# Sign pass with relu on ScalarE, three first weight tiles in buffers of their own, later roots and newly placed hooks in a four-layer transformer kernel

**Profiler page.** How to read it: one execution, slowest core, us unless ns; L and a number is a source line. 1 busy time by engine, 2 the same in 40 slices (tenths; PEclk the granted TensorE clock), 3 DMA queues, 4 the chain that set the end, 5 groups by cost and what they waited for, 6 DMA issues and landing times.

```text
span 1107.7 us, 18030 instructions
## 1 busy us (share of the span) xinstructions
PE 988.8 (89%) x6408; PEld 750.1 (68%) x6408; DVE 730.7 (66%) x1635; ACT 582.0 (53%) x1129; POOL 409.5 (37%) x521
## 2 busy tenths in 40 slices
PE   3799868999988998789999786799999899999998
PEld 2466537788877887665665575566645588888887
DVE  6477765747866657688887766876676365445444
ACT  3788853454534554236667442265565645555553
POOL 5524403445404445523213035423211144444442
PEclk9999988999999999889999988899999999999999
DMA  7956814455430478955431256734620244556553
GB/s 182 243 112 131 165 41 125 139 170 157 157 110 1 118 173 187 171 94 126 120 67 42 77 106 147 155 90 71 134 53 25 50 144 142 161 140 185 158 156 106
DMA packets 82067, 136.54 MB, mean 123 GB/s; under 512 B 11565, under 2 KB 40518, under 8 KB 79546
## 3 DMA queue, kind: packets, MB, share of 16 engines
q1 hardware_dynamic: 71034, 101.93, 31.8%
q0 software_dynamic: 10944, 33.45, 18.0%
HBM read 113.41 MB, written 22.97 MB: 123 GB/s over the span
## 4 chain that ended last, share of the span: by engine, by line
PE 65%; DVE 17%; ACT 5%; issue 4%; POOL 4%; DMA 4%; SPq 1%; DVEq 0%; ACTq 0%; POOLq 0%
PE psum L619 40%; PE psum L912 7%; PE psum L879 6%; PE psum L888 5%; ACT probs L1061 2%; DMA ff_w<-weights_out 2%; PE psum L838 1%; DVE nmx L1374 1%; DVE nmx L1375 1%; DVE nmx L1377 1%; POOL keys L1124 1%; PE psum L720 1%; DVE probs L1468 1%; DVE stat L1614 1%; PE psum L822 1%
## 5 line engine op out<-in xcount | busy, mean ns | idle before, releaser
L619 PE MATMUL psum<-ff_xh,ff_wh 128*128 128x512 f32 x424 | 173.2, 408 | 19.3 <-POOL ff_wl L1939 12.8
L1063 ACT ACTIVATE probs<-psum 128x512 f32<-128x512 f32 x256 | 144.4, 597 | 75.9 <-PE psum L879 72.2
L879 PE MATMUL psum<-queries,keys 128*128 128x512 f32 x384 | 156.3, 436 | 15.5 <-ACT probs L1061 7.9
L619 PE MATMUL psum<-ff_xh,ff_wl 128*128 128x512 f32 x392 | 155.8, 397 | 0.0
L1939 POOL TENSOR_TENSOR ff_wl<-ff_raw,ff_wh 128x512 fp32r<-128x512 f32 x92 | 119.3, 1297 | 97.8 <-ACT ff_wh L1891 97.8
L619 PE MATMUL psum<-ff_wh,ff_hh 128*128 128x256 f32 x456 | 129.9, 289 | 4.0 <-DVE ff_hl L1994 3.8
L888 PE MATMUL psum<-keys,queries 128*128 128x512 f32 x256 | 117.2, 471 | 17.6 <-DVE nmx L1375 7.7
L619 PE MATMUL psum<-ff_wh,ff_hl 128*128 128x256 f32 x456 | 129.5, 288 | 0.0
L1984 DVE TENSOR_TENSOR psum<-ff_s,psum 128x512 f32<-128x512 f32 x98 | 68.2, 696 | 89.4 <-PE psum L619 88.4
L1944 POOL TENSOR_TENSOR ff_wl<-ff_raw,ff_wh 128x256 fp32r<-128x256 f32 x92 | 69.7, 758 | 120.8 <-ACT ff_wh L1898 120.8
L912 PE MATMUL psum<-probs,values 128*32 128x256 f32 x1664 | 110.5, 388 | 2.7 <-DVE probs L1468 2.6
(11 more groups left out here) (270 smaller groups left out, 2169.7 us busy)
## 6 DMA issues: line engine op xcount, KB each, us to landing
ff_w<-weights_out SPq DMA_DIRECT2D x94, 256.0 KB
ff_raw<-in_ff SPq DMA_DIRECT2D x92, 256.0 KB, 4.1
ff_raw<-in_ff SPq DMA_DIRECT2D x106, 128.0 KB, 2.1
keys_out<-keys_turned SPq DMA_DIRECT2D x24, 512.0 KB, 3.7
keys<-keys_out POOLq DMA_DIRECT2D x48, 256.0 KB, 5.1
queries_out<-queries_turned SPq DMA_DIRECT2D x24, 256.0 KB, 5.2
keys<-keys_out POOLq DMA_DIRECT2D x48, 128.0 KB, 5.5
queries<-queries_out POOLq DMA_DIRECT2D x32, 192.0 KB, 3.9
```

What stands on the lines that cost most here:

```text
L619: last = eng.matmul(dst, lhs[i](k), rhs[j](k), start=start and n == 0, stop=stop and n == groups * len(pairs) - 1, skip_group_check=True)
L879: then(eng.matmul(dst, kst[buf(c)][:, pair, kt * P:(kt + 1) * P], qst[buf(c)][:, :, pair, :], start=True, stop=True, skip_group_check=True ...
L1063: ins = eng.activation(dst, src, ACT.Exp, scale=SCALE)
```

**Old kernel.**

| what | value |
| --- | --- |
| median of three runs | 1108.98 us (1107.75 to 1110.89) |
| profiled execution, time | 1109.59 us |
| profiled execution, span | 1107.7 us |
| mean granted TensorE clock | 0.966 |
| TensorE matmul busy | 988.8 us (89%) |
| VectorE busy | 730.7 us (66%) |
| ScalarE busy | 582.0 us (53%) |
| GpSimd busy | 409.5 us (37%) |

**Task.**

```python
x = x + tanh(g_xattn[0]) * L0_xattn(layernorm(x), ctx, ...)   # 16 heads, layer norm of the result
x = x + tanh(g_ffn[0])   * L0_ffn(layernorm(x), ...)          # 8 experts, top 2, and a shared one
x = x + tanh(g_xattn[1]) * L1_xattn(layernorm(x), ctx, mask)  # one head over the memory
x = x + tanh(g_ffn[1])   * L1_ffn(layernorm(x), ...)          # 8 experts, top 2, and a shared one
x = x + tanh(g_xattn[2]) * L2_xattn(layernorm(x), ctx, ...)   # 16 heads, int8 rounding of tokens and weights
x = x + tanh(g_ffn[2])   * L2_ffn(layernorm(x), ...)
x = x + tanh(g_xattn[3]) * L3_xattn(layernorm(x), ctx, ...)   # 16 heads, image and text keys
x = x + tanh(g_ffn[3])   * L3_ffn(layernorm(x), ...)          # 16 experts, top 6, and a shared one

# a routed feed-forward, x of [tokens, D]
combine = top_k(softmax(x @ gate_w.T))                        # [tokens, experts]
out = sum over e of combine[:, e] * ((silu(x @ w_gate[e]) * (x @ w_up[e])) @ w_down[e])  + shared

# the sign pass
hidden = relu((x @ sign(up_w).T) * up_scale)
out = (hidden @ sign(down_w).T) * down_scale * output_scale
```

**Change tried.**

- In the sign pass ScalarE applies relu and the scale from PSUM into SBUF (`ff_s`); VectorE rounds that and takes the rest, both from SBUF. The next gate product into a bank waits for the relu, not for the rest.
- Raw tiles 0 to 2 of a feed-forward have buffers of their own (`FIRST = 3`), and tile 0 also rounded and rest buffers of its own. ScalarE rounds tile 0 inside the attention before (`FIRST_SPLIT`), and tile 1 at the start, in the weighted stages tile 2 with it.
- The root of the variance becomes a hook of its own (`root`), one tile after the statistics, except at the first tile of the second feed-forward.
- The turning of the last batch's heads (`dt`, `dd`) moves from the end of the attention into the feed-forward; the other hooks follow it, and in block 0 the routing inside the attention comes 3 units earlier. The first half's statistics of block 1 are taken during the memory attention, token tile by token tile.
- Some preparations of attentions 2 and 3, and the residual adds of the sign pass, are placed at other tiles.

```diff
+FIRST = 3
+FIRST_SPLIT = ("sc", 3, 20)
...
-LATE = {0: ("ot", "oe", "wo", "wd", "wr", "wn"), 2: ("ot", "oe", "wo", "wd", "wn"),
-        3: ("ot", "oe", "wo", "wd")}
-HOOKS = [{0: [("late", "ot"), ("late", "oe")], 1: [("late", "wo")], 3: [("late", "wd"), ("late", "wr")],
-         4: [("late", "wn")], 5: [("statistics", 1)], 6: [("normal", 1)],
-         7: [("turn", 1), ("halves", 1)], 9: [("logits", 1), ("route", 1, 0), ("route", 1, 1)],
+LATE = {0: ("dt", "dd", "ot", "oe", "wo", "wd", "wr", "wn"), 2: ("dt", "dd", "ot", "oe", "wo", "wd", "wn"),
+        3: ("dt", "dd", "ot", "oe", "wo", "wd")}
+HOOKS = [{1: [("late", "dt", 0), ("late", "dd", 0)], 2: [("late", "dt", 1), ("late", "dd", 1)],
+         3: [("late", "ot"), ("late", "oe")], 4: [("late", "wo")], 5: [("late", "wd")],
+         6: [("late", "wr"), ("late", "wn"), ("statistics", 1)], 7: [("root", 1), ("normal", 1)],
+         8: [("turn", 1), ("halves", 1)], 9: [("logits", 1), ("route", 1, 0), ("route", 1, 1)],
          10: [("route", 1, 2)], 11: [("weights", 1)], 12: [("combine", 1)], 15: [("add", 0)],
          16: [("mem", "scale"), ("extra", 0), ("extra", 1)], 17: [("mem", "round")],
          18: [("mem", "diag"), ("mem", "whole")], 19: [("mem", "spread")], 20: [("mem", "normal")],
...
          23: [("mem", "context1"), ("mem", "normal1")], 24: [("mem", "mask"), ("mem", "turn1")],
          25: [("mem", "kept")]},
          {-1: [("logits", 0), ("route", 0, 0), ("route", 0, 1), ("route", 0, 2)],
-         0: [("weights", 0), ("combine", 0), ("extra", 0), ("statistics", 1)], 1: [("normal", 1)],
+         0: [("weights", 0), ("combine", 0), ("extra", 0), ("statistics", 1), ("root", 1)], 1: [("normal", 1)],
          2: [("turn", 1), ("halves", 1)], 3: [("logits", 1)], 4: [("route", 1, 0)],
          5: [("route", 1, 1)], 6: [("route", 1, 2)], 7: [("weights", 1)], 9: [("combine", 1)],
          11: [("add", 0)]},
-         {0: [("late", "ot")], 1: [("late", "oe")], 2: [("late", "wo"), ("late", "wd")],
-         3: [("late", "wn")], 4: [("statistics", 1)], 5: [("normal", 1)],
-         6: [("turn", 1), ("halves", 1)], 9: [("add", 0), ("extra", 0)]},
-         {0: [("late", "ot"), ("late", "oe")], 1: [("late", "wo")], 2: [("late", "wd")],
-         3: [("statistics", 1)], 4: [("normal", 1)], 5: [("turn", 1)], 6: [("halves", 1)],
-         7: [("logits", 1)], 8: [("route", 1, 0)], 9: [("route", 1, 1)], 10: [("route", 1, 2)],
-         11: [("weights", 1)], 13: [("combine", 1)], 26: [("add", 0)]}]
+         {0: [("late", "dt")], 1: [("late", "dd")], 2: [("late", "ot"), ("late", "oe")],
+         3: [("late", "wo"), ("late", "wd")], 4: [("late", "wn"), ("statistics", 1)], 5: [("root", 1), ("normal", 1)],
+         6: [("turn", 1), ("halves", 1)], 9: [("add", 0, (0, 1))], 10: [("add", 0, (2, 3)), ("extra", 0)], 13: [("extra", 1)]},
+         {1: [("late", "dt", 0), ("late", "dd", 0), ("late", "dt", 1), ("late", "dd", 1)],
+         2: [("late", "dt", 2), ("late", "dd", 2), ("late", "dt", 3), ("late", "dd", 3)],
+         3: [("late", "ot"), ("late", "oe")], 4: [("late", "wo")], 5: [("late", "wd")],
+         6: [("statistics", 1)], 7: [("root", 1), ("normal", 1)], 8: [("turn", 1)], 9: [("halves", 1)],
+         10: [("logits", 1)], 11: [("route", 1, 0)], 12: [("route", 1, 1)], 13: [("route", 1, 2)],
+         14: [("weights", 1)], 16: [("combine", 1)], 26: [("add", 0)]}]
...
 LEADS = {2: {9: [("au", 0), ("kt", 0, 0), ("kt", 0, 1), ("ke", 0, 0), ("ke", 0, 1), ("kw", 0)],
-         12: [("ln", 0)], 13: [("lm", 0)], 14: [("kr", 0, 0), ("xt", 0), ("xe", 0)],
-         15: [("kr", 0, 1), ("q", 0), ("kk", 0, 2)],
-         16: [("tq", 0), ("qe", 0), ("qw", 0), ("ln", 1)],
-         17: [("kt", 1, 0), ("ke", 1, 0), ("lm", 1)],
-         18: [("kt", 1, 1), ("ke", 1, 1), ("xt", 1), ("xe", 1)]},
+         12: [("ln", 0)], 13: [("lm", 0)], 14: [("xt", 0), ("xe", 0)],
+         15: [("q", 0), ("kk", 0, 2), ("ln", 1)],
+         16: [("kr", 0, 0), ("tq", 0), ("qe", 0), ("qw", 0), ("kt", 1, 0), ("ke", 1, 0), ("lm", 1)],
+         17: [("kr", 0, 1), ("kt", 1, 1), ("ke", 1, 1), ("xt", 1), ("xe", 1)],
+         18: [("q", 1), ("kk", 1, 2)]},
...
-         10: [("kp", 0, 1), ("sq", 0, 1), ("ln", 0), ("ms", 0, 1), ("kk", 0, 1), ("lm", 0)],
+         9: [("ln", 0)], 10: [("kp", 0, 1), ("sq", 0, 1), ("lm", 0), ("ms", 0, 1), ("kk", 0, 1)],
...
-MEMORY_HOOKS = {5: [("clear",)], 6: [("statistics", 0)], 7: [("normal", 0)], 8: [("turn", 0), ("halves", 0)]}
+MEMORY_HOOKS = {5: [("clear",), ("statistics", 0)], 6: [("normal", 0)], 7: [("turn", 0), ("halves", 0)]}
...
-FOLLOW = {0: (17.6, 4.6, 13), 2: (30.2, 9.2, 0), 3: (25.6, 9.2, 16)}
+FOLLOW = {0: (17.6, 4.6, 10, 19), 2: (30.2, 9.2, 0, 0), 3: (25.6, 9.2, 16, 22)}
...
-            "s": at(f"ff_s{i}", q, [P, 2, HALF]), "w": [at(f"ff_w{i}{n}", q + 4096 + 2048 * n, [P, HALF]) for n in range(2)] + [ff_w2],
+            "s": at(f"ff_s{i}", q, [P, 2, HALF]), "w": [at(f"ff_w{i}0", q + 4096, [P, HALF]), ff_w2, at(f"ff_w{i}1", q + 6144, [P, HALF])],
+            "wh0": at(f"ff_wh0{i}", k, [P, BW], F32R),
+            "wl0": [at(f"ff_wl0{i}", q + 6144, [P, 2 * D], F32R), at(f"ff_wl1{i}", k + 3072, [P, D], F32R)],
             "hh": at(f"ff_hh{i}", q + 8192, [P, 2, HALF], F32R),
             "hl": at(f"ff_hl{i}", q + 12288, [P, 2, HALF], F32R),
-            "first": [at(f"ff_first{i}{n}", q + 8192 + 4096 * n, [P, BW]) for n in range(2)]})
+            "first": [at(f"ff_first{i}{n}", q + 8192 + 4096 * n, [P, BW]) for n in range(2)] +
+                     [at(f"ff_first{i}2", q + (4096, 1024)[i], [P, BW])]})
...
-        def statistics(self, eng, h):
-            for t in range(4):
-                last = eng.bn_stats(stat[:, 4 + t, :], x[:, 4 * h + t, :])
-            link(eng, "dve", last)
+        def statistics(self, eng, h, taken=False):
+            if not taken:
+                for t in range(4):
+                    last = eng.bn_stats(stat[:, 4 + t, :], x[:, 4 * h + t, :])
+                link(eng, "dve", last)
...
-            return ff["first"][n] if n < 2 else ff_raw[:, n % RAWS, :]
+            return ff["first"][n] if n < FIRST else ff_raw[:, n % RAWS, :]
...
-                w(eng, "f_hr" if sign else "f_sw", n - 1)
-                lhs = [wcols(ff_wh, BG, slot)] + ([] if sign else [wcols(ff_wl, BG, slot)])
+                w(eng, "f_hm" if sign else "f_sw", n - 1)
...
+            def relu(n, slot):
+                w(eng, "f_gf", n + 1)
+                w(eng, "f_w1h", n + 1)
+                w(eng, "f_hr", n - 1)
+                then(eng.activation(ff_s[:, slot, :], product(slot), ACT.Relu, scale=fscale[:, slot:slot + 1]), "f_hm")
...
-            split_up(0, 0)
-            split_down(0, 0)
+            if only_first or f == 1:
+                split_up(0, 0)
+                split_down(0, 0)
+            if only_first:
+                return
             split_up(1, 1)
             split_down(1, 1)
+            if not sign:
+                split_up(2, 0)
+                split_down(2, 0)
             hooks.get(-1, lambda: None)()
-            if not sign:
+            if sign:
+                relu(0, 0)
+                relu(1, 1)
+            else:
                 silu(0, 0)
                 silu(1, 1)
             hooks.get(0, lambda: None)()
-            split_up(2, 0)
-            half_hi(0, 0)
+            if sign:
+                split_up(2, 0)
+            else:
+                half_hi(0, 0)
             hooks.get(1, lambda: None)()
             def body(n):
                 slot = n % 2
                 if n < N - 1:
                     split_up(n + 1, 1 - slot)
-                half_hi(n - 1, 1 - slot)
-                if not sign:
+                if sign:
+                    relu(n, slot)
+                else:
+                    half_hi(n - 1, 1 - slot)
                     silu(n, slot)
-                split_down(n, slot)
+                if sign or n > 2:
+                    split_down(n, slot)
             program(eng, body, does)
-            half_hi(N - 1, (N - 1) % 2)
+            if not sign:
+                half_hi(N - 1, (N - 1) % 2)
...
-            does = {"statistics": lambda e, h: part.root(e, h), "extra": lambda e, i: extra(i),
+            does = {"root": lambda e, h: part.root(e, h), "extra": lambda e, i: extra(i),
...
+            lo_up(2, 0)
+            lo_down(2, 0)
             hooks.get(0, lambda: None)()
-            lo_up(2, 0)
             hooks.get(1, lambda: None)()
             def body(n):
                 if n < N - 1:
                     lo_up(n + 1, 1 - n % 2)
-                lo_down(n, n % 2)
+                if n > 2:
+                    lo_down(n, n % 2)
...
-            def relu(n, slot):
-                w(eng, "f_gf", n + 1)
-                w(eng, "f_w1h", n + 1)
-                then(eng.tensor_scalar(product(slot), product(slot), fscale[:, slot:slot + 1], 0.0,
-                                       ALU.mult, ALU.max), "f_hm")
+            def whole_hi(n, slot):
```

(98 more changed lines are left out.)

33 lines of the change are left out of this document (17 added, 16 removed).

**Forecast.** TensorE's matmuls, with gaps, were taken to set the pace in the feed-forwards and the seams before them. Gains of 5 + 5 + 1 + 1 = 12 us less 2 us left 10 us: 1099 us, range 1089 to 1108 us.

**Effect.** The edit saved 1.6% of the run time.

| | before | changed |
| --- | --- | --- |
| median time, 4 runs each | 1109.93 us | 1092.53 us (1090.65 to 1095.67) |
| ratio to before, 95% interval | | 0.9836 [0.9814, 0.9857] |
| span of the profiled execution | 1107.7 us | 1088.8 us (its time 1090.65 us) |
| mean granted TensorE clock | 0.966 | 0.967 |
| TensorE / VectorE busy | 988.8 / 730.7 us | 985.1 / 726.0 us |

The account below looks back on a forecast made before the run.

Parts of the forecast that it names:

- Sign pass: In the sign pass, ScalarE's relu into SBUF, earlier gate products and later turning of the last heads recover 5 of 10.9 us.
- Roots: In the three weighted feed-forward stages, delaying GpSimd's root by a tile frees some 1.7 us each: 5 us.
- Routing and statistics: Earlier routing in the first stage shortens the combination-weights wait, 1 us; statistics taken during the memory attention, 1 us more.
- The give-back: First weight splits, now inside ScalarE's attention work, and waits that move to the next seam cost 2 us.

**Why the forecast time was right and its sum was not.**

The prediction was 1099 us, in a range of 1089 to 1108 us. The measured 1092.53 us lies in it, and the direction is right, but the gain is 17.4 us where 10 us were forecast, and most of it comes from another place. That the time lies in the range is in good part luck: the source that paid most is not in the sum.

**The main cause is the seam between block 0's attention and its feed-forward.** A kernel with only that part of the change (last heads turned behind the first gate products, weight tile 0 split inside the attention, routing 3 units earlier, and the third raw buffer with its earlier rounding) took 1101.23 us against 1111.46 us of the kernel before on the same chip, ratio 0.9897 [0.9869, 0.9925]: 10.2 us. From the last weighing to the second gate product TensorE needed 12.41 us before and 3.85 us after. Two waits lay side by side there. With the turning alone put back to the attention's end the stretch was 12.43 us; with the turning alone on the kernel before it was 7.94 us, because the first product then waited 2.46 us for the rests of weight tile 0. Only both together remove it. This shows what the seam is worth alone. Taken out of the changed kernel it shows less in time: with the turning put back the ratio to before was 0.9852 [0.9811, 0.9892] instead of 0.9836, some 2 us, though in the trace the second gate product came 8.1 us later and the span was 10.8 us longer.

**Part of it is the clock.** In the 12.41 us of before TensorE was busy for 7.61 us at a mean granted clock of 0.74: after the idle 2.47 and 1.83 us the products ran at 1.2 GHz (granted clock 0.50 from the first gate product to the second), 0.63 us each; in the changed kernel it went from the weighing into the products without a gap, at 2.4 GHz and 0.39 us each. From the first gate product to the second are 5.25 us before (169.38 to 174.63 us) and 2.85 us after (161.97 to 164.82 us), so 2.4 of the 8.6 us are clock. The Trainium skill's page "TensorE: Matmul & The Clock Gate", section "Part 1: The HAM clock gate", has the clock follow how busy the engine was, with half rate as the idle state; this stretch agrees (0.74 with the gaps, 1.00 without).

**The failed step.** The prediction counted the later turning of the heads only in the sign pass, inside its 5 us, and gave block 0 no more than the earlier routing and a third of the roots. The weight split inside the attention stood in it as a cost only. It read the idle time of the two stretches from 614 to 702 us and never that of block 0's start, where the trace showed TensorE idle between 164.5 and 169.4 us but for one turning. What it left out measured 8.6 us at this place.

**Sign pass, 5 us forecast.** The division of work is worth that: put back alone it lengthened the stage from 61.77 to 68.07 us. But the stage took 61.56 us before, so the placements that came with it took the gain back, 3.75 us of it in one longer wait of TensorE for the residual adds (5.01 instead of 1.26 us); 2.16 us came at the stage's start. The term failed in its net, not in its mechanism. VectorE's relu in PSUM took a median of 0.749 us, the rounding copy in SBUF that replaces it 0.424 us, and the rest 0.692 us from SBUF as from PSUM (0.691 us):

```profile
L1989 DVE TENSOR_SCALAR psum<-psum,fscale x16: 744/749/758, 620.7 to 672.5; 128x512 f32<-128x512 f32 x16
...
L1994 DVE TENSOR_TENSOR ff_hl<-psum,ff_hh x16: 678/691/693, 622.6 to 673.9; 128x512 fp32r<-128x512 f32 x16
```

```profile
L2040 DVE CAST ff_hh<-ff_s x16: 415/424/1372, 599.8 to 653.4; 128x512 fp32r<-128x512 f32 x16
L2047 DVE TENSOR_TENSOR ff_hl<-ff_s,ff_hh x16: 691/692/695, 600.3 to 653.8; 128x512 fp32r<-128x512 f32 x16
```

(instructions on the sign pass's tiles before, then changed: minimum, median and maximum in ns). The pass with two sources gains nothing from SBUF. The pass with one source is 0.33 us shorter there, though it is also another operation, a copy for a product and a maximum. That fits what the Trainium skill's page "VectorE: DVE Perf Modes" says in "Mode 2×_2P — use both read ports for one tensor": a single float32 source in SBUF can use both read ports, a two-tensor operation cannot; the trace agrees (0.424 against 0.692 us).

**Roots, 5 us forecast.** The sum gave each of the three weighted stages some 1.7 us, but in block 1 the root stays with the statistics, so only two of them gain. With the roots put back TensorE waited 9.8 us for weight rests instead of 3.7 us, but 6.7 instead of 12.0 us for the rests of hidden values: both together grew by 0.8 us. The total of a wait was taken for what its removal is worth. Behind it stood VectorE's statistics, which hold up the hidden rests at the same place. Where the root moved, the loss with the roots put back was 1.3 us in block 3 (55.39 instead of 54.12 us for the same twelve tiles, clock 1.00 in both) and 2.0 us in block 0 (30.14 instead of 28.19 us from the sixth tile's gate product to the eleventh's, part of it clock, 0.89 instead of 0.94). The kernel before took 54.26 and 28.27 us for these tiles, with other work placed among them, so net the two loops gained next to nothing. The ratio to before was 0.9834 [0.9788, 0.988], beside the changed kernel's 0.9836; the interval is too wide to decide between these sizes and 5 us.

**Routing and statistics, 1 us each.** The last weighing of block 0 came 1.25 us earlier (162.22 to 160.97 us), about as forecast, but the wait for the combination weights, which the prediction wanted to shorten, grew from 1.8 to 2.8 us. The statistics in the memory attention brought nothing that shows.

**Not forecast at all:** the second half of block 1's feed-forward, 56.28 to 51.48 us, and as much in all kernels with the new placement of attention 2's preparations; 2.4 us of it went again right behind it in the changed kernel. That the later loads of keys free GpSimd for the weight rests is what the chain suggests; it was not isolated.

**The give-back, 2 us forecast,** stands between the two traces at another place. The end of block 3's attention grew by 4.6 us, at a lower clock. The lines are from the 200th last weighing product to the last, before and changed: length, busy us of TensorE's products, its weight loads, VectorE, ScalarE and GpSimd with their instructions, granted clock, DMA share and GB/s.

```profile
844.66:881.69 37.03, 32.72 (x302) 18.59 (x301) 17.62 (x67) 24.21 (x47) 2.09 (x3) 1.00 0.18 35
```

```profile
823.66:865.28 41.62, 37.15 (x301) 20.00 (x301) 17.89 (x67) 24.99 (x49) 4.05 (x5) 0.88 0.19 41
```

Not all of it is the change's. In two kernels with this stretch as before it took 38.41 and 38.63 us (clock 0.96), in four with it as changed 39.98 to 40.05 us (0.91). By these some 1.5 us go with the change, an estimate, and the rest with the clock of the one execution that was traced. The seam behind it gives more back: from the last weighing of block 3's attention to the first gate product are 4.52 us before and 0.98 us after.

What stays open: the kernels with one part put back have spans 2.4 to 10.8 us above the changed kernel's 1088.8 us, but ratios hardly apart from its own, and their intervals are 8 to 10 us wide, so the shares beside the main cause are sizes at a place and not times, and the main cause's own share within the whole change is not settled. With the split of weight tile 0 put back to the start of block 0's feed-forward the seam took 8.79 us instead of 3.85 us, and still the kernel took 1092.67 us, ratio 0.9811 [0.9776, 0.9846]: no loss that shows.

**What to carry to other kernels.**

Where one stage hands over to the next, list every operand that the first instruction of the new stage waits for; two waits side by side hide each other: here removing one showed nothing at the place, removing the other about half. The total of a wait is not what its removal is worth: look at what the engine would wait for next at that moment, and at the clock behind it. A gain of one division of work and the cost of what is placed into its loop can cancel, so each is measured with the other in place.

**What the runs showed of the hardware.**

A gap of some 5 us with little work cost TensorE more than itself: the 12 products after it ran at half clock, 0.63 instead of 0.39 us each. 12 products ran at half clock also behind a wait of 2.46 us, in the kernel that splits weight tile 0 at the start of block 0's feed-forward again. The clock also fell at the end of block 3's attention in the changed kernel, to a mean of 0.88, in a stretch in which TensorE was busy for 37.15 of 41.62 us; before it was 1.00 with 32.72 of 37.03 us. In two other kernels with the same placement as before it was 0.96 there. The busy share alone does not tell these apart, and the cause was not found.
